# Node one-hots for eight tiles of edges in one bf16 VectorE instruction, tile index innermost

## The chip, the cores and the metric

One core of a Trainium2 chip runs the whole program. The metric is the device time of one execution in microseconds (us), as a median of runs. Engines are TensorE (PE, with its weight loads PEld), VectorE (DVE), ScalarE (ACT), GpSimd (POOL) and SyncE (SP, which issues most of the transfers).

## The reference

Four blocks follow each other on x, 256 nodes x 512 features, each of the form x = x + block(layernorm(x)): a graph convolution, a small table-like block, a message-passing block over 8192 edges, and a mixture of experts. The change touches only the adjacency matrix of the first one:

```python
src, dst = edge_index                      # 8192 int32 indices each, 0..255
adj = jnp.zeros((256, 256))
adj = adj.at[src, dst].set(1.0)
adj = adj.at[dst, src].set(1.0)
adj = adj + jnp.eye(256)
deg = jnp.sum(adj, axis=1)
dinv = 1.0 / jnp.sqrt(deg)
adj = adj * dinv[:, None] * dinv[None, :]
x = x + adj @ (layernorm(x) @ weight) + bias
```

## The kernel before, in words

The 8192 edges form 64 tiles of 128 edges, one edge per partition, and the tiles form 8 chunks of 8 (CT = 8, NT = 64, N = 256 nodes, NC = 2 halves of the nodes). `onehots_of` (line 1209) runs on VectorE. For each tile and each end of the edge, one `tensor_scalar` compares a row of the numbers 0 to 255 (`iota_bf`) with the index of each partition's edge (`idx_cols`, float32): 128x256 bf16 out, `oh_s` for the sources and `oh_d` for the destinations, 16 instructions per chunk. There are two buffers by parity of the chunk, so chunk c waits until chunk c-2 has been counted. The semaphore `onehots` rises after each half chunk.

`count` (line 813) runs on TensorE: per tile and half of the nodes one matmul with `oh_s` as weights (128 columns) and `oh_d` as moving operand (256 columns), 16 matmuls per chunk, all accumulated in the PSUM tensor pa. After 8 chunks pa holds how often each pair (source, destination) occurs. VectorE copies it (`counts`, line 1238), TensorE transposes it, VectorE adds both, clips to 1 and adds the identity (`adj`), sums (`deg`), and GpSimd takes the power -1/2 (`dinv`, line 423).

The order on each engine is written out by hand. TensorE puts other work between the chunks: transposes of edge attributes after chunk 1 and 4 (line 787), transposes of xn after chunk 2 (line 774), the low parts of edge attributes after 3 and 5 (line 809), halves of the product with the first weight after 3 and 4 (line 825). VectorE has the first layer norm between chunk 0 and 1 (lines 1190 to 1195). ScalarE, in this order, has the parts of edge attributes (lines 482, 488), then the high parts of three weights (lines 507 to 512), then `y0_hi` (line 517), the rows scaled by dinv, which the convolution (line 868) needs. All later stages depend on it: two more norms, zT, the node products (line 897), storing them, and the gathers of GpSimd that feed the message loop.

Ahead of the first chunk VectorE makes its constants: `iota_row`, `iota_bf`, `node_id`, `ramp`, then from the transposed indices in PSUM `idx_rows` and `idx_cols` (lines 1200 to 1206). `idx_cols` is also used later by `dst_onehots` in the message loop.

Of the kernel before, what the change touches and what calls it, by code (L numbers as in the profile page):

```python
# [7 lines left out]
BF16 = mybir.dt.bfloat16  # L8
I32 = mybir.dt.int32
U32 = mybir.dt.uint32  # L10
ALU = mybir.AluOpType
# [3 lines left out]
P = 128  # L15
# [5 lines left out]
def gnn_ffn_stack(nc, x, src, dst, edge_attr, w0, b0, w1, b1, w2, b2, w3, b3, w4, b4, gamma1, beta1,  # L21
                  wg, bg, fw1, fb1, fw2, fb2, gamma2, beta2, out):
    N, D = x.shape
    E, EA = edge_attr.shape
    NC, DC = N // P, D // P
    NT = E // P
# [3 lines left out]
    CT = 8  # L30
# [11 lines left out]
    with ExitStack() as ctx:  # L42
# [5 lines left out]
        cursor = [(nc.sbuf_base + 31) // 32 * 32]  # L48

        def sb(name, shape, dt):  # L50
            size = 4 if dt in (F32, F32R, I32, U32) else 2
            for n in shape[1:]:
                size *= n
            t = nc.alloc_sbuf_tensor_at(name, shape, dt, offset=cursor[0])
            cursor[0] += (size + 31) // 32 * 32
            return t
# [2 lines left out]
        zeros_pp = sb("zeros_pp", [P, P], F32)  # L59
        iota_i = sb("iota_i", [P, N], I32)  # L60
        iota_row = sb("iota_row", [P, N], F32)
        iota_bf = sb("iota_bf", [P, N], BF16)
        node_i = sb("node_i", [P, NC], I32)
        node_id = sb("node_id", [P, NC], F32)
        minus_half = sb("minus_half", [P, NC], F32)
        idx_cols = sb("idx_cols", [P, 2, NT], F32)
# [20 lines left out]
        rows_at = cursor[0]  # L87
# [37 lines left out]
        deg = sb("deg", [P, NC], F32)  # L125
        dinv = sb("dinv", [P, NC], F32)
        x1 = sb("x1", [P, NC, D], F32)
        y1 = sb("y1", [P, NC, D], F32)
        ohT = nc.alloc_sbuf_tensor_at("ohT", [P, 2, NC, SE], F32R, offset=cursor[0] - 2 * NC * D * 4)
        flags = sb("flags", [P, 5, NC], F32)  # L130
# [9 lines left out]
        xn_shift = sb("xn_shift", [P, NC], F32)  # L140
        x2_scale = sb("x2_scale", [P, NC], F32)
        x2_shift = sb("x2_shift", [P, NC], F32)
        w1c_raw = nc.alloc_sbuf_tensor_at("w1c_raw", [P, D], F32, offset=rows_at + 2 * DC * D * 4 + 4 * P * 4)
        assert max(cursor[0], edge_end) <= nc.sbuf_usable_end, (cursor[0], edge_end)

# [1 line left out]

        zT_hi = nc.alloc_sbuf_tensor_at("zT_hi", [P, DC, N], F32R, offset=xin_at)

        oh_s = nc.alloc_sbuf_tensor_at("oh_s", [P, 2, CT, N], BF16, offset=rows_at)  # L150
        oh_d = nc.alloc_sbuf_tensor_at("oh_d", [P, 2, CT, N], BF16, offset=rows_at + 2 * CT * N * 2)
        minus_eye = nc.alloc_sbuf_tensor_at("minus_eye", [P, 2, P], F32R, offset=ohd_at)
        minus_raw = nc.alloc_sbuf_tensor_at("minus_raw", [P, 2, P], F32, offset=ohd_at + 2 * P * 4)
        xs_hi = nc.alloc_sbuf_tensor_at("xs_hi", [P, NC, D], F32R, offset=over + DC * SE * 4)
# [79 lines left out]
        pa, pb, pc, pg = (ctx.enter_context(nc.psum_tensor(n, [P, 2, 512], F32)) for n in ("pa", "pb", "pc", "pg"))  # L234
# [15 lines left out]
        def l2_banks(s, half):  # L250
# [13 lines left out]
        consts, idx_f_ready, idxT_ps, dve_link, onehots, counted = map(sem, (  # L264
            "consts", "idx_f_ready", "idxT_ps", "dve_link", "onehots", "counted"))
# [506 lines left out]
        def _(pe):  # L772
            def transposed(dest, source, rows_in):
                return pe.transpose(dest, source, ident[0:rows_in, 0:rows_in])  # L774
# [4 lines left out]
            for k in range(2):  # L779
                last = transposed(pc[:, 0, k * NT:(k + 1) * NT], idx_f[:, k, :], NT)  # L780
# [31 lines left out]

            def count(c, parity, start, stop):
                for t in range(CT):
                    if t % (CT // 2) == 0:

                        pe.wait_ge(onehots, 2 * c + t // (CT // 2) + 1)
                    for k in range(NC):
                        last = pe.matmul(pa[:, k, 0:N], oh_s[:, parity, t, k * P:(k + 1) * P], oh_d[:, parity, t, :],
                                         start=start and t == 0, stop=stop and t == CT - 1)  # L820
                last.then_inc(counted, 1)

# [8 lines left out]
            for c in range(NCH):  # L831
# [3 lines left out]
                elif c == 2:  # L835
                    pe.wait_ge(xn_ready, NC)
                    for n in range(NC):
                        for k in range(DC):
                            last = transposed(pg.rearrange("p b (k n) -> p (b k) n", n=N)[:, k, n * P:(n + 1) * P],
                                              xn[:, n, k * P:(k + 1) * P], P)  # L840
# [13 lines left out]
            for k in range(NC):  # L854
                for j in range(NC):
                    last = transposed(pg[:, 0, k * N + j * P:k * N + (j + 1) * P], counts[:, j, k * P:(k + 1) * P], P)
# [7 lines left out]
            for k in range(NC):  # L864
                pe.wait_ge(y0_lo_ready, k + 1)
                for n in range(NC):
                    for part in (y0_hi, y0_lo):
                        last = pe.matmul(pa[:, n, :], adj[:, k, n * P:(n + 1) * P], part[:, k, :],
                                         start=k == 0 and part is y0_hi, stop=k == NC - 1 and part is y0_lo)
# [8 lines left out]
            for n in range(NC):  # L878
                pe.wait_ge(z_ready, n + 1)
                for k in range(DC):  # L880
                    last = transposed(pc[:, n, k * P:(k + 1) * P], z[:, n, k * P:(k + 1) * P], P)
                last.then_inc(zT_ps, 1)
            ea_raw_part(7)
            for g, dest in enumerate((pa, pg)):
# [5 lines left out]
                for n in range(NC):  # L890
# [3 lines left out]
                    at = slice(n * P, (n + 1) * P)  # L894
                    for k in range(DC):
                        for a, b in ((zT_hi, w1_hi), (zT_hi, w1_lo), (zT_lo, w1_hi)):
                            last = pe.matmul(dest[:, n, :], a[:, k, at], b[:, g, k, :],  # L897
                                             start=k == 0 and a is zT_hi and b is w1_hi, stop=k == DC - 1 and a is zT_lo)
# [157 lines left out]
            for n in range(NC):  # L1056
# [4 lines left out]
                for k in range(DC):  # L1061
                    last = transposed(pb[:, n, k * P:(k + 1) * P], agg[:, n, k * P:(k + 1) * P], P)
# [5 lines left out]
            for c in range(DC):  # L1068
                for k in range(DC):
                    for a, b in ((w3b_hi, aggT_hi), (w3b_lo, aggT_hi), (w3b_hi, aggT_lo)):  # L1070
                        last = pe.matmul(uT_ps(c), a[:, k, c * P:(c + 1) * P], b[:, k, :], start=False,
                                         stop=k == DC - 1 and b is aggT_lo)
# [8 lines left out]
            for k in range(DC):  # L1081
                pe.wait_ge(u_lo, k + 1)
                for n in range(NC):
                    for a, b in ((uT_hi, w4_hi), (uT_hi, w4_lo), (uT_lo, w4_hi)):
                        last = pe.matmul(pg[:, n, :], a[:, k, n * P:(n + 1) * P], b[:, k, :],
                                         start=False, stop=k == DC - 1 and a is uT_lo)
# [4 lines left out]
            for n in range(NC):  # L1091
                pe.wait_ge(tok_ready, n + 1)
                for k in range(DC):
                    last = transposed(pc[:, n, k * P:(k + 1) * P], tok[:, n, k::DC], P)
# [3 lines left out]
            for n in range(NC):  # L1098
                pe.wait_ge(tokT_ready, n + 1)
                for k in range(DC):  # L1100
                    last = pe.matmul(pa[:, n, 0:EX], tokT[:, k, n * P:(n + 1) * P], wg_sb[:, k, :], start=k == 0, stop=k == DC - 1)
# [45 lines left out]
            for n in range(NC):  # L1147
                last = transposed(pc[0:EX, 0, n * P:(n + 1) * P], gates[:, n, :], P)
# [30 lines left out]
        def _(dve):  # L1179
            linked = [0]  # L1180

            def link(ins):

                linked[0] += 1
                ins.then_inc(dve_link, 1)
                dve.wait_ge(dve_link, linked[0])
# [11 lines left out]
            dve.tensor_copy(idx_f[:, :, :], idx_i[:, :, :]).then_inc(idx_f_ready, 1)  # L1198
            dve.wait_ge(consts, 5)
            dve.tensor_copy(iota_row[:, :], iota_i[:, :])  # L1200
            dve.tensor_copy(iota_bf[:, :], iota_i[:, :])
            dve.tensor_copy(node_id[:, :], node_i[:, :])
            link(dve.tensor_copy(ramp[:, :, :, :], ramp_i[:, :, :, :]))
            dve.wait_ge(idxT_ps, 1)
            dve.tensor_copy(idx_rows[:, :, :], pc[:, 0, 0:2 * NT].rearrange("p (k t) -> p k t", k=2)).then_inc(idx_rows_ready, 1)
            link(dve.tensor_copy(idx_cols[:, :, :], pc[:, 0, 0:2 * NT].rearrange("p (k t) -> p k t", k=2)))


            def onehots_of(c, parity, first=False):
                if not first:  # L1210

                    dve.wait_ge(counted, c - 1)
                for t in range(CT):
                    for dest, k in ((oh_s, 0), (oh_d, 1)):
                        at = c * CT + t
                        last = dve.tensor_scalar(dest[:, parity, t, :], iota_bf[:, :], idx_cols[:, k, bass.ds(at, 1)], None, ALU.is_equal)  # L1216
                    if t % (CT // 2) == CT // 2 - 1:
                        last.then_inc(onehots, 1)

            def onehot_pair(i):  # L1220
                onehots_of(2 * i, 0)
                onehots_of(2 * i + 1, 1)

            onehots_of(0, 0, True)
            dve.wait_ge(ld_x, 16)
            layer_norm_moments(xin, 0)
# [21 lines left out]
            for c in range(NC):  # L1248

                last = dve.tensor_tensor(x1[:, c, :], xin[:, c, :], b0_rows[:, :], ALU.add)  # L1250
# [16 lines left out]
            for c in range(NC):  # L1267
                last = dve.scalar_tensor_tensor(out=x1[:, c, :], in0=pa[:, c, :], scalar=dinv[:, c:c + 1], in1=x1[:, c, :],
                                                op0=ALU.mult, op1=ALU.add)
# [5 lines left out]
            for c in range(NC):  # L1275
                last = dve.tensor_scalar(y1[:, c, 0:160], x1[:, c, 0:160], moments[:, 1, c, 0:1], rstd[:, 1, c:c + 1],
                                         ALU.subtract, ALU.mult)
# [56 lines left out]
            for which in range(2):  # L1334
                for k in range(NC):
                    last = dve.tensor_scalar(ohT[:, which, k, :], idx_first[:, which, :], node_id[:, k:k + 1], None, ALU.is_equal)
# [223 lines left out]
            for c in range(NC):  # L1560
                last = dve.tensor_tensor(x2[:, c, :], x2[:, c, :], beta1_rows[:, :], ALU.add)
# [40 lines left out]
            for c in range(NC):  # L1602
                last = dve.tensor_tensor(logits[:, c, :], pa[:, c, 0:EX], bg_rows[:, :], ALU.add)
# [5 lines left out]
            for c in range(NC):  # L1609
                last = dve.tensor_scalar(probs[:, c, :], probs[:, c, :], small[:, 3, c:c + 1], None, ALU.mult)  # L1610
            link(last)
            for c in range(NC):
                last = dve.max(top[:, c, :], probs[:, c, :])
            link(last)
            for c in range(NC):
                last = dve.max_index(top_at[:, c, :], top[:, c, :], probs[:, c, :])
            link(last)
            link(dve.tensor_copy(top_atf[:, :, :], top_at[:, :, :]))
            for c in range(NC):
                last = dve.tensor_scalar(chosen[:, c, :], iota_row[:, 0:EX], top_atf[:, c, 0:1], None, ALU.is_equal)  # L1620
            link(last)
            for c in range(NC):
                last = dve.scalar_tensor_tensor(out=chosen[:, c, :], in0=iota_row[:, 0:EX], scalar=top_atf[:, c, 1:2],
                                                in1=chosen[:, c, :], op0=ALU.is_equal, op1=ALU.add)
# [81 lines left out]
```

## Time and profile before

| | |
|---|---|
| median of 3 runs | 553.72 us (553.27 to 555.93) |
| the profiled execution | 558.49 us, its span 556.7 us |
| TensorE busy | 514.8 us, 92% |
| VectorE busy | 444.6 us, 80% |
| ScalarE busy | 382.5 us, 69% |
| GpSimd busy | 170.7 us, 31% |

All rows come from the one profiled execution. Times in them count from the start of its span. The busy time of an engine adds up instructions that may overlap a little; the distance between two starts tells what an instruction costs its engine in a row of equal ones. PEclk is the granted TensorE clock as a share of full speed, so 1.00 is 2.4 GHz and 0.50 is 1.2 GHz.

### The profile page before, as it was taken

How to read it: one execution, taken by the hardware profiler on the slowest of the kernel's cores; microseconds unless marked ns; L12 is line 12 of the kernel's file. 1: busy time of each engine (PE TensorE's matmuls, PEld its weight loads, DVE VectorE, ACT ScalarE, POOL GpSimd, SP SyncE). 2: the span in 40 equal slices, each digit the busy share in tenths (PEclk: the TensorE clock that was granted, in tenths of full speed). 3: DMA queues.
4: the chain of work that ended last, by engine and by line, in shares of the span. 5: the costliest groups of instructions: out<-in, count | busy, mean ns of one | idle time of the engine just before them, and what ended most of it. 6: DMA issues, size and time to landing. Idle time of an engine off the chain costs nothing.

```text
span 556.7 us, 7172 instructions
## 1 busy us (share of the span) xinstructions
PE 514.8 (92%) x2561; PEld 422.1 (76%) x2561; DVE 444.6 (80%) x706; ACT 382.5 (69%) x407; POOL 170.7 (31%) x148
## 2 busy tenths in 40 slices
PE   4988986989999999999999999999898399999995
PEld 2765765868888888888888888888776277888884
DVE  7977556389789988988988998898887868765675
ACT  1478546299789989999998999999885414333430
POOL 2023388361553563574465456100000200000001
PEclk9997897889999999999999999999999769999999
DMA  8930165331422432342342243106008835555301
GB/s 229 297 84 2 38 191 173 127 113 40 151 75 83 145 105 72 125 132 62 108 151 70 88 144 95 57 1 245 1 0 261 270 94 152 189 171 196 124 1 39
DMA packets 38703, 65.42 MB, mean 118 GB/s; under 512 B 11348, under 2 KB 19800, under 8 KB 38680
## 3 DMA queue, kind: packets, MB, share of 16 engines
q1 hardware_dynamic: 29080, 33.66, 19.5%
q0 software_dynamic: 9600, 31.46, 18.8%
q8 instruction: 13, 0.21, 0.2%
q14 instruction: 10, 0.08, 0.1%
HBM read 63.54 MB, written 1.57 MB: 117 GB/s over the span
## 4 chain that ended last, share of the span: by engine, by line
PE 76%; DVE 11%; ACT 4%; issue 4%; POOL 3%; DMA 1%; DVEq 0%; SPq 0%; POOLq 0%
PE pc L953 27%; PE pg L965 9%; PE pg L1137 8%; PE pb L934 5%; PE pb L1113 4%; PE pa L934 4%; PE pa L1113 4%; POOL edge_rows L447 3%; PE pb L920 2%; PE pa L920 2%; PE pc L774 2%; PE pa L897 1%; DVE oh_d L1216 1%; DVE oh_s L1216 1%; PE pb L1015 1%
## 5 line engine op out<-in xcount | busy, mean ns | idle before, releaser
L447 POOL DMA_INDIRECT edge_rows<-xs_rows,idx_rows x60 | 83.7, 1395 | 123.0 <-PE pa L934 98.9
L953 PE MATMUL pc<-w_hi,h_hi 128*128 128x512 f32 x232 | 92.9, 400 | 2.4 <-DVE pre L1401 2.4
L953 PE MATMUL pc<-w_hi,h_lo 128*128 128x512 f32 x232 | 91.2, 393 | 0.0
L953 PE MATMUL pc<-w_lo,h_hi 128*128 128x512 f32 x232 | 91.0, 392 | 0.0
L580 ACT ACTIVATE t<-t 128x1024 f32<-128x1024 f32 x62 | 65.6, 1058 | 14.6 <-DVE t L1361 13.6
L447 POOL DMA_INDIRECT edge_rows<-xd_rows,idx_rows x60 | 65.6, 1094 | 18.3 <-issue 18.3
L582 ACT ACTIVATE t<-t 128x1024 f32<-128x1024 f32 x62 | 65.8, 1061 | 2.0
L467 POOL TENSOR_TENSOR rstd<-var_eps,minus_half 128x1 f32<-128x1 f32 x6 | 4.9, 810 | 197.9 <-DVE var_eps L1568 197.9
L953 PEld LDWEIGHTS pc<-w_hi,h_hi 128*128 128x128 f32 x232 | 44.3, 191 | 11.4 <-issue 2.8
L1401 DVE TENSOR_TENSOR pre<-pc,b_rows 128x512 f32<-128x512 f32 x58 | 37.2, 683 | 18.7 <-PE pc L953 18.7
L953 PEld LDWEIGHTS pc<-w_hi,h_lo 128*128 128x128 f32 x232 | 44.0, 190 | 9.4
L953 PEld LDWEIGHTS pc<-w_lo,h_hi 128*128 128x128 f32 x232 | 44.2, 191 | 8.7
L1367 DVE SCALAR_TENSOR_TENSOR t<-t,pre 128x1024 f32<-128x1024 f32 x30 | 36.6, 1220 | 14.9 <-ACT t L582 14.9
L1357 DVE TENSOR_SCALAR t<-t 128x1024 f32<-128x1024 f32 x62 | 43.8, 707 | 4.7 <-ACT t L557 4.5
L965 PE MATMUL pg<-m_lo,ohd 128*128 128x512 f32 x120 | 46.7, 390 | 0.0
L965 PE MATMUL pg<-m_hi,ohd 128*128 128x512 f32 x120 | 46.7, 389 | 0.0
L569 ACT ACTIVATE t<-pre 128x1024 f32<-128x1024 f32 x30 | 31.6, 1053 | 19.0 <-DVE pre L1401 19.0
L1392 DVE TENSOR_TENSOR m_lo<-t,m_hi 128x1024 fp32r<-128x1024 f32 x30 | 36.7, 1223 | 6.5 <-ACT m_hi L596 6.5
L1361 DVE SCALAR_TENSOR_TENSOR t<-t 128x1024 f32<-128x1024 f32 x32 | 39.2, 1225 | 1.1
L1387 DVE TENSOR_TENSOR h_lo<-t,h_hi 128x1024 fp32r<-128x1024 f32 x32 | 37.7, 1217 | 1.1 <-ACT h_hi L589 1.1
L596 ACT ACTIVATE m_hi<-t 128x1024 fp32r<-128x1024 f32 x30 | 31.8, 1061 | 6.9 <-DVE t L1367 6.1
L751 ACT ACTIVATE gT_hi<-pc 128x1024 fp32r<-128x1024 f32 x7 | 7.2, 1024 | 42.1 <-PE pc L774 42.1
(332 smaller groups left out, 1201.3 us busy)
## 6 DMA issues: line engine op xcount, KB each, us to landing
fw_raw<-in_L_ffn_W_dram SPq DMA_DIRECT2D x16, 1024.0 KB, 7.7
w_sb<-in_L_gnn_W_dram SPq DMA_DIRECT2D x2, 2048.0 KB, 10.5
fb_rows<-in_L_ffn_b_dram SPq DMA_DIRECT2D x8, 256.0 KB, 5.9
ea_raw<-in_edge_attr_dram SPq DMA_DIRECT2D x8, 128.0 KB, 5.0
w_sb<-in_L_gnn_weight_dram SPq DMA_DIRECT2D x1, 1024.0 KB, 7.8
w_raw<-in_L_gnn_W_dram SPq DMA_DIRECT2D x1, 1024.0 KB, 7.9
w_sb<-in_L_gnn_W_dram SPq DMA_DIRECT2D x1, 1024.0 KB, 11.4
edge_rows<-xs_rows,idx_rows POOLq DMA_INDIRECT x60, 3.9
```

Of the source, the lines that this page charges most:

```text
L447: pool.indirect_dma_start(edge_rows[:, s % 2, which, t, :], None, (xs_rows, xd_rows)[which][:, :], bass.IndirectOffsetOnAxis(idx_rows[:, w ...
L580: act.activation(t[:, half], t[:, half], ACT.Ln, bias=1.0 if square_here else 2.0).then_inc(layer["ln"], 1)
L582: act.activation(t[:, half], t[:, half], ACT.Exp, scale=-1.0).then_inc(layer["r"], 1)
L934: last = pe.matmul(dest[:, t * P:(t + 1) * P], edge_rows[:, parity, which, t, cols], ident[:, :], start=False, stop=which == 1 and t == TP ...
L953: last = pe.matmul(dest[:, j, :], a[:, parity, k, at], b[:, k, :], start=n == 0, stop=n == 3 * DC - 1)
L965: last = pe.matmul(pg[:, n, :], ohd[:, parity, 2 * half + j, n * P:(n + 1) * P], part[:, half, j, :], start=first and half == 0 and j == 0 ...
L1113: last = pe.matmul(dest[:, n, :], a[:, k, at], b[:, parity, :, k, :], start=k == 0 and a is tokT_hi and b is fw1_hi, stop=k == DC - 1 and ...
L1137: last = pe.matmul(pg[:, n, :], a[:, k, at], b[:, parity, k, :], start=False, stop=final and k == HC // P - 1 and a is lo)
L1357: dve.tensor_scalar(t[:, half], t[:, half], EXP_CAP, None, ALU.min).then_inc(layer["cap"], 1)
L1361: dve.scalar_tensor_tensor(out=t[:, half], in0=t[:, half], scalar=2.0, in1=t[:, half], op0=ALU.add, op1=ALU.mult).then_inc(layer["square"], 1)
L1387: dve.tensor_tensor(h_lo[:, parity, 2 * half:2 * half + 2, :], t1[:, half], h_hi[:, parity, 2 * half:2 * half + 2, :].bitcast(F32), ALU.su ...
L1401: dve.tensor_tensor(pre2[:, half, j, :], source[:, j, :], b2_rows[:, :], ALU.add).then_inc(l2["pre"], 1)
```

## The change

The row of node numbers is replaced by `iota_rep`, a bf16 tensor in which each number stands eight times in a row (made once, 2048 elements per partition, in the memory of `y1`, which is used later). The indices are also kept as `idx_bf` in bf16. One `tensor_tensor` per end of the edge and chunk compares `iota_rep` with the chunk's eight indices, repeated for each node. The one-hot tensors change their layout from (tile, node) to (node, tile): the tile is innermost. The matmuls are the same in number and size, but both operands take every eighth element. The semaphore rises once per chunk.

```diff
-        iota_bf = sb("iota_bf", [P, N], BF16)
+        y1_at = cursor[0]
         y1 = sb("y1", [P, NC, D], F32)
+        iota_rep = nc.alloc_sbuf_tensor_at("iota_rep", [P, N, CT], BF16, offset=y1_at)
+        idx_bf = sb("idx_bf", [P, 2, NT], BF16)
-        oh_s = nc.alloc_sbuf_tensor_at("oh_s", [P, 2, CT, N], BF16, offset=rows_at)
-        oh_d = nc.alloc_sbuf_tensor_at("oh_d", [P, 2, CT, N], BF16, offset=rows_at + 2 * CT * N * 2)
+        oh_s = nc.alloc_sbuf_tensor_at("oh_s", [P, 2, N, CT], BF16, offset=rows_at)
+        oh_d = nc.alloc_sbuf_tensor_at("oh_d", [P, 2, N, CT], BF16, offset=rows_at + 2 * CT * N * 2)
             def count(c, parity, start, stop):
                 for t in range(CT):
-                    if t % (CT // 2) == 0:
-                        pe.wait_ge(onehots, 2 * c + t // (CT // 2) + 1)
+                    if t == 0:
+                        pe.wait_ge(onehots, c + 1)
                     for k in range(NC):
-                        last = pe.matmul(pa[:, k, 0:N], oh_s[:, parity, t, k * P:(k + 1) * P], oh_d[:, parity, t, :],
+                        last = pe.matmul(pa[:, k, 0:N], oh_s[:, parity, k * P:(k + 1) * P, t], oh_d[:, parity, :, t],
                                          start=start and t == 0, stop=stop and t == CT - 1)
-            dve.tensor_copy(iota_bf[:, :], iota_i[:, :])
+            dve.tensor_copy(iota_rep[:, :, :], iota_i[:, :].unsqueeze(2).broadcast_to((P, N, CT)))
-            link(dve.tensor_copy(idx_cols[:, :, :], pc[:, 0, 0:2 * NT].rearrange("p (k t) -> p k t", k=2)))
+            link(dve.tensor_copy(idx_bf[:, :, :], pc[:, 0, 0:2 * NT].rearrange("p (k t) -> p k t", k=2)))
+            dve.tensor_copy(idx_cols[:, :, :], pc[:, 0, 0:2 * NT].rearrange("p (k t) -> p k t", k=2))
-                for t in range(CT):
-                    for dest, k in ((oh_s, 0), (oh_d, 1)):
-                        at = c * CT + t
-                        last = dve.tensor_scalar(dest[:, parity, t, :], iota_bf[:, :], idx_cols[:, k, bass.ds(at, 1)], None, ALU.is_equal)
-                    if t % (CT // 2) == CT // 2 - 1:
-                        last.then_inc(onehots, 1)
+                for dest, k in ((oh_s, 0), (oh_d, 1)):
+                    of_chunk = idx_bf[:, k, bass.ts(c, CT)].unsqueeze(1).broadcast_to((P, N, CT))
+                    last = dve.tensor_tensor(dest[:, parity, :, :], iota_rep[:, :, :], of_chunk, ALU.is_equal)
+                last.then_inc(onehots, 1)
```

## Rows read from the trace of the kernel before

**Rows 1.** The page, part 1: engine, busy us (share), instructions

```profile
PE 514.8 (92%) x2561; PEld 422.1 (76%) x2561; DVE 444.6 (80%) x706; ACT 382.5 (69%) x407; POOL 170.7 (31%) x148
```

**Rows 2.** The chain that ended last, in order: start us, us, what

```profile
19.73 1.05 PE pa L819 x8
...
23.79 1.75 PE pa L819 x16
...
27.69 1.75 PE pa L819 x16
...
39.29 0.70 ACT y_hi L517
```

**Rows 3.** Timeline of VectorE: start us, us, engine, line, operation, count

```profile
4.20 0.28 DVE L1201 CAST iota_bf<-iota_i 128x256 bf16<-128x256 int32 x1
4.40 0.15 DVE L1202 CAST node_id<-node_i 128x2 f32<-128x2 int32 x1
...
5.30 0.29 DVE L1216 TENSOR_SCALAR oh_s<-iota_bf,idx_cols 128x256 bf16<-128x256 bf16 x1
5.51 0.28 DVE L1216 TENSOR_SCALAR oh_d<-iota_bf,idx_cols 128x256 bf16<-128x256 bf16 x1
...
8.45 1.28 DVE L1190 BATCH_NORM_STATS2 stats<-xin 128x6 f32<-128x512 f32 x2
...
10.12 0.28 DVE L1216 TENSOR_SCALAR oh_s<-iota_bf,idx_cols 128x256 bf16<-128x256 bf16 x1
...
32.55 0.28 DVE L1216 TENSOR_SCALAR oh_d<-iota_bf,idx_cols 128x256 bf16<-128x256 bf16 x1
```

**Rows 4.** Timeline of TensorE in the counting stage

```profile
7.02 3.60 PE L819 MATMUL pa<-oh_d,oh_s 128*128 128x256 bf16 x16 [2.35 <-DVE oh_d L1216]
11.83 3.60 PE L819 MATMUL pa<-oh_d,oh_s 128*128 128x256 bf16 x16 [1.21 <-DVE oh_d L1216]
...
15.97 1.91 PE L819 MATMUL pa<-oh_d,oh_s 128*128 128x256 bf16 x16
...
19.73 0.77 PEld L819 LDWEIGHTS pa<-oh_d,oh_s 128*128 128x128 bf16 x8 [0.38 <-DVE oh_d L1216]
...
30.47 3.67 PE L819 MATMUL pa<-oh_d,oh_s 128*128 128x256 bf16 x32
```

**Rows 5.** Windows: stretch, length, busy of each engine (count), PEclk, DMA share, GB/s

```profile
16.00:34.20 18.20, 18.03 (x130) 13.29 (x127) 16.33 (x84) 8.77 (x12) 0.00 (x0) 1.00 0.96 247
...
54.70:56.50 1.80, 1.76 (x9) 1.77 (x10) 0.44 (x1) 1.73 (x4) 1.28 (x1) 0.50 0.00 0
...
444.50:447.00 2.50, 2.11 (x8) 1.46 (x8) 1.20 (x3) 0.64 (x2) 0.66 (x1) 0.50 0.01 4
```

**Rows 6.** Timeline of all engines behind the last chunk

```profile
34.18 0.69 DVE L1238 COPY counts<-pa 128x512 f32<-128x512 f32 x1 [1.34 <-PE pa L819]
...
37.35 1.91 ACT L512 ACTIVATE w_hi<-w_raw 128x2048 fp32r<-128x2048 f32 x1
...
37.91 1.08 POOL L423 TENSOR_TENSOR dinv<-deg,minus_half 128x2 f32<-128x2 f32 x1 [26.88 <-DVE deg L1246]
```

**Rows 7.** Groups of VectorE instructions, shapes apart: busy us, mean ns, idle before

```profile
L1357 DVE TENSOR_SCALAR t<-t 128x1024 f32<-128x1024 f32 x62 | 43.8, 707 | 4.7 <-ACT t L557 4.5
L1387 DVE TENSOR_TENSOR h_lo<-t,h_hi 128x1024 fp32r<-128x1024 f32 x32 | 37.7, 1217 | 1.1 <-ACT h_hi L589 1.1
...
L1352 DVE TENSOR_TENSOR w_lo<-w_raw,w_hi 128x2048 fp32r<-128x2048 f32 x1 | 2.3, 2280 | 0.0
```

**Rows 8.** Timeline of TensorE in a run of float32 matmuls

```profile
74.74 0.40 PE L927 MATMUL pa<-ohT,xs_hi 128*128 128x512 f32 x1
74.97 0.40 PE L927 MATMUL pa<-ohT,xs_lo 128*128 128x512 f32 x1
```

**Rows 9.** Weight loads of two transposes: count, ns min/median/max, first and last start

```profile
L774 PEld LDWEIGHTS pc<-ident,z x8: 182/230/231, 54.7 to 56.1; 128*128 128x128 f32 x8
...
L774 PEld LDWEIGHTS pc<-ident,tok x8: 196/223/231, 444.8 to 446.3; 128*128 128x128 f32 x8
```

## The prediction

> **What bounds the stage now.** I read the page first: over the whole span TensorE is the busiest engine and VectorE the next [rows 1]. An average says nothing about a change that touches only the first 34 us, so I went to the chain of work that ended last, in order of time, cut to the first 40 us. From 19.73 us it runs through TensorE: the rest of chunk 3 to 20.78, counting chunks of 1.75 us (16 matmuls, 0.109 us apart) from 23.79 and 27.69, and between them edge-attribute transposes and the product with the first weight, then through ScalarE's conversions of weights to the first scaled rows y_hi at 39.29 [rows 2]. Before 19.73 the same chain is all one-hot instructions of VectorE. The timeline of VectorE gives their prices: the first starts at 5.30, the next 0.20 later, the last ends near 32.8; 128 instructions at 0.196 us are 25.1 us [rows 3]. The timeline of TensorE shows the two sides of the handover: the counting matmuls of chunks 0 and 1 take 3.60 us each (0.213 apart, the pace of the lower of the two clock levels, though the clock column says 1.00 there), from 15.97 on a chunk takes 1.75 to 1.9 [rows 4]. From 16.0 to 34.2 TensorE is busy 18.03 of 18.20 us, VectorE 16.33 [rows 5]. So from 16 us on the counting stage is bound by TensorE; VectorE, two buffers ahead, holds it up once more (0.38 us at 19.73) [rows 4]. The last chunk ends at 34.14, counts start at 34.18, dinv ends at 38.99, and y_hi waits 0.3 us longer only because ScalarE's weight conversions end at 39.26 [rows 2, 6].
>
> **The change, part by part.**
>
> VectorE, one-hots. 128 small instructions become 16 of 128x2048 with two tensor inputs. No row shows this form in bf16. Its bounds [rows 7]: two tensor inputs of 1024 four-byte elements take 1217 ns, of 2048 take 2280 ns, so about one element per cycle. If two bf16 elements pass per cycle the new one takes about 1.22 us, start to start 1.13; if one, 2.28 and about 2.2. I take 1.13. The same rows show that packing is possible with one tensor input: 1024 four-byte elements in 707 ns, two per cycle. A chunk is then ready 2.35 us after its start (now 3.2), and the sum is 18.1 us in place of 25.1. The Trainium skill (VectorE: DVE Perf Modes, the perf-mode tier table) gives two-tensor operations on bf16 in SBUF twice the rate; by it the fast value holds, and no run here shows it yet.
>
> VectorE, start. The cast of 256 indices (next start 0.20 us later [rows 3]) becomes one of 2048 elements: 1.14 at two per cycle, up to 2.2 at one. I take +0.94. idx_cols is now also copied after a new copy idx_bf, +0.2. The first one-hot starts at about 6.4 in place of 5.30.
>
> TensorE, start. Counting could begin after four tiles (7.02); now it waits for the whole chunk: 6.43 + 2.35, so 8.85. Chunk 0 at 0.213 per matmul ends at 12.3. The layer-norm block between chunks costs VectorE 1.67 us [rows 3], so chunk 1 is ready at 12.7 (now its first half at 11.8). Chunk 1 ends at 16.2 in place of 15.3: +0.9. What hides chunk 0's late start is that TensorE was idle from 10.62 to 11.83 anyway.
>
> TensorE, reads. This is the part that the description leaves out. Both operands are now read with a step of eight bf16 elements, 16 bytes between neighbours, in place of side by side. What rows show of fetching: float32 matmuls of 512 columns start 0.23 us apart at full clock, four columns to 16 bytes, so 16 bytes per 1.8 ns [rows 8]; today's counting fetches 16 bytes per 3.4 ns (eight columns in 0.109 x 8 / 256). At its full pace the changed matmul would need a new 16 bytes for every column, each 0.42 ns: four times faster than any row shows. The weight loads have a near relative: the transposes of tok load weights with a step of 16 bytes, and take 223 ns against 230 for z side by side [rows 9], but both at a granted clock of 0.50 [rows 5], with 1.7 ns per column. That says a step of 16 bytes is free at 1.7 ns per column and nothing about 0.42. Bounds per matmul of 256 columns: 0.109 us (free) and 256 x 1.7 = 0.43 us. Between them lies 0.213, the spacing of the same matmul when it takes columns at half rate [rows 4]. I take that: it is the nearest row of this very instruction, and twice as fast per fetch as rows 8. The weight load (128 columns) is half as long and stays under the matmul.
>
> The Trainium skill (Advanced Engine Details and Errata, SBUF Cachelines) speaks against the change: SBUF is read in 16-byte lines, and a read that gets a new line for each access pays. By it an estimate would be the same half rate or worse, where free reads would leave the sum near zero.
>
> **The sum** (full-rate chunk 1.75, slow chunk 16 x 0.213 = 3.41). Chunks 0 and 1 already run at 3.41. Chunk 1 ends at 16.2; transposes 0.6; chunk 2 to 20.2; 0.9; chunk 3 to 24.5; then the work between chunks as now, 3.0 (20.78 to 23.79), 2.15 (25.54 to 27.69) and 1.0 (29.44 to 30.47) [rows 2, 4]: chunk 4 to 30.9, chunk 5 to 36.5, chunks 6 and 7 to 44.5. VectorE keeps ahead: chunk c starts when c-2 is counted and needs 2.35, less than any 3.41. Six chunks at +1.66 are +10.0, the late chunk 1 +0.9, the stall at 19.7 -0.4: counting ends +10.4. ScalarE's conversions, behind chunk 5 only, shift by 7.0 and end at 46.3; dinv ends at 49.4. So y_hi, at 39.29 now, comes at 49.4: **+10.1 us**, with dinv as its new releaser. Everything up to the gathers follows y_hi (convolution, norms, zT, products), and GpSimd's w_lo is queued behind dinv; no transfer is late, since none but the stores of results is still to come in that stretch. Against the profiled execution (span 556.7, time 558.49) this is 568.6; the median of the runs is 4.8 lower than that execution, 553.72, so I forecast 563.8. The case's own range is 562 to 566: the transposes of z and the first products now run at clock 0.50 [rows 5], and a shifted pattern could gain or lose about 2 us.
>
> **Rivals.**
>
> Free reads (not slower). If the stride costs nothing, chunks 2 to 7 keep 1.75 and the chain stays TensorE's. Only the start counts: +0.9 if chunk 1 runs at half pace, -0.9 if the clock has risen by then. For: the weight loads of tok. Against: the factor four. Time 552.8 to 554.6. It decides as soon as a matmul costs under about 0.13 us.
>
> The 7 us that VectorE saves reach the end. If TensorE only followed VectorE, the last one-hot would be ready at 26.3, counting end near 28.2, 5.9 us earlier: 547.8. Against: TensorE's 18.03 of 18.20 us. Even with every chunk at full pace from the start, chunk 3 waits for its one-hots until 17.8 and ends 1.0 us earlier than now. Nearly excluded.
>
> One element per cycle in the comparison. A chunk costs VectorE 4.4; from 6.4, with the layer norm, the last is ready at 43.3, counting ends at 45.2 to 46.9, +11 to +13: 565 to 567, whatever the reads cost. For: the broadcast operand, eight indices read again for each node. Against: its inner step is one element.
>
> Dearer fetches. At 0.43 us per matmul a chunk takes 6.8; counting runs on end from 8.85 with about 7.7 us of other work and ends near 71: 590.6. At 0.32 us it is about 577.
>
> **Chances and range.** Half-rate reads 0.48; free reads 0.20; one element per cycle 0.12; dearer than half rate 0.15; VectorE's saving passed on 0.05. The range leaves out the last two (0.20): 552.5 to 568. Half a per cent is 2.8 us, about what can be told from no change. Faster by more: 0.05; within: 0.19 (free reads but for a slip in the clock); slower: 0.76.
>
> **What would show it.** Duration and spacing of the counting matmuls from 16 us on: near 0.38 us long and 0.213 apart if right, 273 ns and 0.109 if reads are free. One-hot instructions: 16, near 1.22 us; 2.28 means the other rival. Counts starting at 44.5; TensorE first busy on them at 8.85; y_hi released by GpSimd's dinv, ScalarE idle some 3 us before it. From y_hi to the end the trace should be that of now, 10 us later. The prediction is wrong if the counting matmuls keep their spacing, if it goes past 0.25 us, or if a clock drop opens in the stage.

## The result: 604.85 us, 9.2% slower, and the profile after

The median of 4 runs is 604.85 us (603.99 to 605.44) against 553.85 (553.27 to 555.93) before: ratio 1.0917, 95% interval 1.0891 to 1.0943. That is 51.0 us more, where 10.1 were forecast. The profiled execution after took 605.31 us, its span 603.4. The profiled execution before was 4.6 us above its own median, so spans differ by 46.7 only; the difference is in later stages and is told below.

The page after, parts 1 and 2: busy us of each engine, then the granted clock in 40 slices of 15 us (its first slices read full speed where the spacings below show half pace):

```profile
PE 561.2 (93%) x2561; PEld 428.6 (71%) x2561; DVE 439.4 (73%) x595; ACT 382.5 (63%) x407; POOL 170.8 (28%) x148
...
PEclk9997558897999999999999999999999968999999
```

TensorE is busy 46.4 us longer with the same 2561 instructions [rows 1], VectorE 5.2 us less. Groups after, shapes apart, in the first 85 us (busy us, mean ns, idle before):

```profile
L821 PE MATMUL pa<-oh_d,oh_s 128*128 128x256 bf16 x128 | 59.7, 638 | 4.3 <-DVE oh_d L1218 4.3
L827 PE MATMUL pc<-w_sb,xnT 128*128 128x512 f32 x10 | 9.2, 1069 | 0.0
...
L1218 DVE TENSOR_TENSOR oh_s<-iota_rep,idx_bf 128x2048 bf16<-128x2048 bf16 x8 | 9.8, 1224 | 40.9 <-PE pa L821 40.9
L1218 DVE TENSOR_TENSOR oh_d<-iota_rep,idx_bf 128x2048 bf16<-128x2048 bf16 x8 | 9.7, 1218 | 0.0
```

VectorE does what was hoped: a comparison of 2048 bf16 elements takes 1.22 us, the time that 1024 float32 elements took in the kernel before [rows 7]. But a counting matmul takes 638 ns. The chain after, in order of time, shows how far apart they start (16 matmuls are one chunk):

```profile
6.35 1.13 DVE oh_s L1218
7.49 1.14 DVE oh_d L1218
...
8.68 14.86 PE pa L821 x32
23.53 0.85 PE pb L789 x4
24.39 7.30 PE pa L821 x16
31.68 1.71 PE pg L776 x8
33.39 7.29 PE pa L821 x16
40.68 0.85 PE pb L789 x4
41.54 1.15 PE pb L811 x2
42.68 3.71 PE pc L827 x4
46.39 7.31 PE pa L821 x16
...
67.21 14.79 PE pa L821 x32
...
83.89 5.75 PE pc L827 x8
...
90.50 1.92 PE pa L870 x8
```

A chunk takes 7.30 us, 0.457 per matmul, or 1.78 ns for each of its 256 columns; before, 1.75 us and 0.109 [rows 2, 4]. The second thing to see: the work between the chunks is also slower. From the chain of the kernel before:

```profile
21.88 1.91 PE pc L825 x4
...
25.54 0.44 PE pb L787 x4
```

Four transposes now take 0.85 in place of 0.44, four matmuls of the product with the first weight 3.71 in place of 1.91. TensorE runs most of the work between the chunks at half pace. Behind the last chunk (timeline of all engines):

```profile
82.02 0.69 DVE L1239 COPY counts<-pa 128x512 f32<-128x512 f32 x1 [14.29 <-PE pa L821]
...
83.68 5.95 PE L827 MATMUL pc<-w_sb,xnT 128*128 128x512 f32 x8
...
86.21 1.08 POOL L425 TENSOR_TENSOR dinv<-deg,minus_half 128x2 f32<-128x2 f32 x1 [74.20 <-DVE deg L1247]
...
87.32 0.69 ACT L519 ACTIVATE y_hi<-pc,dinv 128x512 fp32r<-128x512 f32 x1 [11.38 <-POOL dinv L425]
...
89.67 0.69 ACT L519 ACTIVATE y_hi<-pc,dinv 128x512 fp32r<-128x512 f32 x1 [1.66 <-PE pc L827]
```

counts starts at 82.02, 47.8 us later than before [rows 6]. These 47.8 are: 128 matmuls in 58.6 us where two chunks of 3.4 and six of 1.75 took 17.3, +41.3; the work between them 14.5 in place of 8.0, +6.5; the late start at 8.68, +1.7, against about 1.7 of waits for VectorE that are gone. The second half of y_hi then waits for the product with the first weight, 5.95 us at half pace (3.60 before), another +1.6 or so: the first layer output x starts at 92.44, before at 42.98, +49.5. dinv releases only the first half of y_hi. The chain that ended last runs from counts through TensorE's own queue (the product at 83.89, the convolution L870 at 90.50), not through dinv.

From x on the two traces do the same work, and their distance goes 49.1 (store of xs, 66.58 to 115.64), 48.0 (transposes of tok), 46.7 (end). The execution before was a long one: its first 24 expert matmuls took 7.97 us, after 6.70. Against the trace of e8 below, whose x starts at 43.04 as late as before and whose span is 552.9, the distance is 49.4 at x and 50.5 at the end, near the 51.0 of the medians.

### The profile page after: what moved, and what is told of

Same layout as the page of the kernel before. It is cut to its first block, busy times and chain, and to the rows that moved or that the text cites. A ratio compares the mean times of both kernels' runs of the same rounds, so it can differ in the third digit from the quotient of the medians.

```text
span 603.4 us, 7005 instructions
## 1 busy us (share of the span) xinstructions
PE 561.2 (93%) x2561; PEld 428.6 (71%) x2561; DVE 439.4 (73%) x595; ACT 382.5 (63%) x407; POOL 170.8 (28%) x148
## 4 chain that ended last, share of the span: by engine, by line
PE 81%; DVE 8%; issue 3%; POOL 3%; ACT 2%; DMA 1%; DVEq 0%; SPq 0%; POOLq 0%
PE pc L955 25%; PE pa L821 10%; PE pg L967 8%; PE pg L1139 7%; PE pb L936 4%; PE pb L1115 4%; PE pa L936 4%; PE pa L1115 4%; POOL edge_rows L449 3%; PE pb L922 2%; PE pc L827 2%; PE pa L922 2%; PE pc L776 2%; PE pa L899 1%; PE pb L1017 1%
## 5 line engine op out<-in xcount | busy, mean ns | idle before, releaser
L449 POOL DMA_INDIRECT edge_rows<-xd_rows,idx_rows x60 | 64.1, 1068 | 18.3 <-issue 18.3
L821 PE MATMUL pa<-oh_d,oh_s 128*128 128x256 bf16 x128 | 59.7, 638 | 4.3 <-DVE oh_d L1218 4.3
L821 PEld LDWEIGHTS pa<-oh_d,oh_s 128*128 128x128 bf16 x128 | 18.7, 147 | 43.6 <-issue 39.1
L967 PE MATMUL pg<-m_hi,ohd 128*128 128x512 f32 x120 | 46.7, 389 | 0.0
L967 PE MATMUL pg<-m_lo,ohd 128*128 128x512 f32 x120 | 46.7, 389 | 0.0
L1218 DVE TENSOR_TENSOR oh_s<-iota_rep,idx_bf 128x2048 bf16<-128x2048 bf16 x8 | 9.8, 1224 | 40.9 <-PE pa L821 40.9
```

The costliest lines, as they stand in the source:

```text
L449: pool.indirect_dma_start(edge_rows[:, s % 2, which, t, :], None, (xs_rows, xd_rows)[which][:, :], bass.IndirectOffsetOnAxis(idx_rows[:, w ...
L821: last = pe.matmul(pa[:, k, 0:N], oh_s[:, parity, k * P:(k + 1) * P, t], oh_d[:, parity, :, t], start=start and t == 0, stop=stop and t == ...
L967: last = pe.matmul(pg[:, n, :], ohd[:, parity, 2 * half + j, n * P:(n + 1) * P], part[:, half, j, :], start=first and half == 0 and j == 0 ...
```

## Experiments

Theory M: a matmul that takes its moving operand with a step pays a fixed time per fetch, here 1.78 ns per column, whatever the clock; e4, e5 and e9 ask whether a fetch is 16 bytes. Rivals: theory W, the stepped weight load; theory C, two cycles per column at a clock that happens to be at half. Each run is compared with the kernel before, on the same chip.

**e1 and e2: which operand.**

```diff
 e1: weights stepped, moving operand side by side
+ last = pe.matmul(pa[:, k, 0:N], oh_s[:, parity, k * P:(k + 1) * P, t], oh_d[:, parity, t, :], ...)
 e2: weights side by side, moving operand stepped
+ last = pe.matmul(pa[:, k, 0:N], oh_s[:, parity, t, k * P:(k + 1) * P], oh_d[:, parity, :, t], ...)
 both: the stepped operand by one tensor_tensor per chunk, the other by eight tensor_scalar
```

> Edit: only the weights (oh_s, one tensor_tensor per chunk) keep the tile innermost; the moving operand oh_d is made as before, eight tensor_scalar per chunk, its columns side by side. Theory M (the step of the moving operand costs a fixed time per column, 0.457 us / 256 = 1.8 ns): counting matmuls return to 0.109 apart at full clock, counting ends near 34 to 35 us, time 553 to 556. Theory W (the step of the weights holds up each load and so each matmul): 0.457 apart as with the change, time about 604. Theory C (every stepped read costs two cycles, on either operand, and the clock stays at half): between, 0.2 apart or more, 563 or more.

> Edit: the mirror image: only the moving operand oh_d has the tile innermost, the weights oh_s are side by side. Theory M: as the change, 0.457 us apart, 603 to 606 us. Theory W: as before the change, 0.109 apart, 553 to 556. If both operands share the cost, each of the two kernels lies between 554 and 604 and their excesses add up to about 51 us.

Measured: e1 556.29 us, ratio 1.0043 (1.0016 to 1.0071); e2 605.15, 1.0905 (1.0877 to 1.0932). The tile views (count, ns min/median/max), e1 and then e2:

```profile
L822 PEld LDWEIGHTS pa<-oh_d,oh_s x128: 140/144/171, 9.4 to 34.5; 128*128 128x128 bf16 x128
L822 PE MATMUL pa<-oh_d,oh_s x128: 272/273/433, 9.4 to 34.6; 128*128 128x256 bf16 x128
```

```profile
L822 PE MATMUL pa<-oh_d,oh_s x128: 610/632/637, 9.4 to 81.4; 128*128 128x256 bf16 x128
```

The moving operand is the whole cost that the time shows. The stepped weight load does get longer, 144 ns where the side-by-side one has a median of 98 before, but it is loaded under the matmul: with full pace and no wait for VectorE, matmuls are again 0.109 apart (a chunk from 24.05 to 25.80). With both operands stepped they are 0.457 apart, with the moving one alone 0.452. Theory W falls. e1 starts counting at 9.39 in place of 7.02, since chunk 0 waits for a whole chunk of both kinds. In its trace that leaves x 0.4 us later than before (43.41 against 42.98). The medians are 2.0 apart, as four of e1's ten executions took 558.9 to 560.4 us; what sets those apart stays open.

**e3 and e10: which clock.**

```diff
 e3: chunks 0 to 3 as before the change, 4 to 7 as with it (e10: the other way round)
+ s_t, d_t = ((oh_s_old[:, parity, t, at_k], oh_d_old[:, parity, t, :]) if c < 4 else
+             (oh_s[:, parity, at_k, t], oh_d[:, parity, :, t]))
```

> Edit: chunks 0 to 3 as before the change, chunks 4 to 7 as with it, so that the stepped matmuls start when TensorE has run at its full pace (0.109 us per matmul) for some 8 us. Theory M (1.8 ns per column whatever the clock): 0.457 apart from the first matmul of chunk 4 on, four chunks at 7.3 in place of 1.75, so about +22 us and some more for the work between at half pace: 576 to 580. Theory C (two cycles per column; 0.457 came from half clock times two): 0.213 to 0.23 apart at the start of chunk 4, 1.66 to 2 us more per chunk, 560 to 565 if the clock holds, and a jump to 0.457 inside the stage where it falls.

> Edit: the mirror of e3: chunks 0 to 3 as with the change, 4 to 7 as before it. If the half pace of the other TensorE work comes from the stepped matmuls (few columns per time), it ends some us after chunk 3: chunks 5 to 7 at 0.109 per matmul, and the excess over before is 4 x 7.3 less 2 x 3.4 + 2 x 1.75, about 19 us, plus 2 to 4 of half-pace work: 575 to 579. If TensorE stays at half pace to the end of the stage whatever it does: chunks at 0.213, 585 or more.

Measured: e3 582.62 us, ratio 1.0504 (1.048 to 1.0529); e10 577.87, 1.0417 (1.0388 to 1.0445). Timeline of TensorE in e3, where the stepped chunks begin at 26.30:

```profile
21.54 1.92 PE L827 MATMUL pa<-oh_d_old,oh_s_old 128*128 128x256 bf16 x16
23.29 0.60 PE L792 MATMUL pb<-ident,ea_raw 128*128 128x128 f32 x4
...
24.48 1.98 PE L833 MATMUL pc<-w_sb,xnT 128*128 128x512 f32 x4
26.30 7.50 PE L827 MATMUL pa<-oh_d,oh_s 128*128 128x256 bf16 x16
33.63 1.03 PE L792 MATMUL pb<-ident,ea_raw 128*128 128x128 f32 x4
34.46 2.51 PE L833 MATMUL pc<-w_sb,xnT 128*128 128x512 f32 x4
36.81 7.49 PE L827 MATMUL pa<-oh_d,oh_s 128*128 128x256 bf16 x16
...
46.23 14.84 PE L827 MATMUL pa<-oh_d,oh_s 128*128 128x256 bf16 x32
```

Windows of e3 (last columns: granted clock, DMA share, GB/s):

```profile
28.00:30.00 2.00, 2.00 (x6) 0.62 (x5) 0.00 (x0) 0.00 (x0) 0.00 (x0) 1.00 1.07 203
...
34.00:36.00 2.00, 2.00 (x7) 1.17 (x6) 2.00 (x2) 1.18 (x2) 0.00 (x0) 0.57 0.01 3
...
38.00:40.00 2.00, 2.00 (x6) 0.60 (x5) 0.00 (x0) 0.00 (x0) 0.00 (x0) 1.00 0.00 0
...
50.00:56.00 6.00, 6.00 (x15) 1.93 (x14) 0.00 (x0) 5.00 (x3) 0.00 (x0) 0.50 0.00 0
```

TensorE comes in at full pace (the product before takes 1.98), and the stepped chunk still takes 7.3. The chunk from 36.81 has a granted clock of 1.00 up to 42, the two from 46.23 have 0.50: 0.457 and 0.458 per matmul. So 0.457 is not half clock times two; theory C falls. It is not the traffic of transfers either: their share is 1.07 under the first of these chunks and 0.00 under the others. The clock is a consequence. Under the stepped matmuls it falls to 1.2 GHz near 32 us, is back at 2.4 from 36 to 42, and falls again to stay at 0.50; the transposes at 33.63 take 1.03 us in place of 0.60. In all of these windows PE is busy without a gap. e10, on the TensorE timeline, shows the way back:

```profile
43.06 3.78 PE L833 MATMUL pc<-w_sb,xnT 128*128 128x512 f32 x4
46.63 2.61 PE L827 MATMUL pa<-oh_d_old,oh_s_old 128*128 128x256 bf16 x16
49.08 0.60 PE L792 MATMUL pb<-ident,ea_raw 128*128 128x128 f32 x4
```

The time of e10 is inside the 575 to 579 forecast for it. Once the matmuls are side by side again (from 40.95 no stepped one runs), chunk 4 goes over to full pace halfway. The clock column reads 1.00 there throughout; in the first slices of these traces it misses a half pace that the spacings show, as in rows 4. e3 came 2.6 us above the range of theory M. On the timelines its convolution starts 28.0 us later than before (68.82 against 40.81): 22.3 from four chunks at 7.33 in place of 1.75; 2.7 because its first half runs later (the fifth chunk starts at 26.30, before at 23.63), which the forecast left out; 1.9 from half-pace work between the chunks and 1.1 behind them.

**e4, e5 and e9: how the price goes with the step.**

```diff
 G = 4 (e4), G = 2 (e5); e5 also with the semaphore per half chunk and iota_rep of [P, N, 2]
+ oh_s = ... [P, 2, CT // G, N, G] ...
+ of_group = idx_bf[:, k, bass.ds(c * CT + g * G, G)].unsqueeze(1).broadcast_to((P, N, G))
+ last = dve.tensor_tensor(dest[:, parity, g], iota_rep[:, :, 0:G], of_group, ALU.is_equal)
 e9: both parities in a node's row
+ oh_s = ... [P, N, 2, CT] ...
```

> Edit: four tiles innermost in place of eight: four tensor_tensor of 128x1024 per chunk, both operands of the matmuls read with a step of 8 bytes. Theory M with a price per 16 bytes fetched: two columns share a fetch, so half of 0.457, about 0.23 us per matmul: counting ends about 13 us later than before, 565 to 568. Theory C (only a step of 16 bytes or more pays): 0.109 at full clock, counting ends near 34 to 35 us, 553 to 556. A price per stepped column whatever the step: 604.

> Edit: two tiles innermost (eight tensor_tensor of 128x512 per chunk, iota_rep of 512 elements, the semaphore per half chunk as before the change); both matmul operands are read with a step of 4 bytes. Theory M with a price per 16 bytes fetched (0.457 us for 256 fetches): four columns share a fetch, 0.457 / 4 = 0.114 us per matmul, hardly above the 0.109 of side-by-side columns: counting ends near 34.5 us, time 553.5 to 555.5. A price for any step of two elements or more: 0.23 or 0.46 apart, 567 or 604.

> Edit: the change, with the two parities side by side in each node's row ([P, N, 2, CT]), so that both operands are read with a step of 32 bytes and VectorE writes rows of 16 bytes with gaps of 16. Theory M with a price per 16 bytes fetched: a column costs one fetch as with a step of 16 bytes, 0.457 us per matmul and 603 to 606 us. If the price goes on rising with the step: 0.9 us per matmul and about 660. VectorE's 1.22 us per instruction should stay if its writes come in whole rows of 16 bytes.

Measured: e4 566.98 us, ratio 1.0227 (1.0201 to 1.0253); e5 554.73, 1.0003 (0.9983 to 1.0023); e9 605.2, 1.091 (1.0885 to 1.0935). The last two chunks in e4 and in e5, from the timelines of TensorE:

```profile
38.93 7.52 PE L821 MATMUL pa<-oh_d,oh_s 128*128 128x256 bf16 x32
```

```profile
30.11 3.80 PE L821 MATMUL pa<-oh_d,oh_s 128*128 128x256 bf16 x32
```

And the third chunk in e9:

```profile
24.60 7.67 PE L821 MATMUL pa<-oh_d,oh_s 128*128 128x256 bf16 x16
```

The last matmul's own length stands beyond its start, so 32 spacings are 7.52 less about 0.18: 0.230 us apart in e4, 0.113 in e5. With a step of 16 bytes it is 0.457, with 32 bytes (e9) 0.469. So:

| step, bytes | columns per 16 bytes | spacing, us | ns per 16 bytes |
|---|---|---|---|
| 2 (before) | 8 | 0.109 | 3.4 |
| 4 (e5) | 4 | 0.113 | 1.77 |
| 8 (e4) | 2 | 0.230 | 1.80 |
| 16 (the change) | 1 | 0.457 | 1.78 |
| 32 (e9) | 1 | 0.469 | 1.83 |

From four columns per fetch down the price is one fetch of 16 bytes, about 1.8 ns. With eight columns per fetch (before) the fetches are not what bounds the matmul: 0.109 us is the time of its 256 columns. At a step of 32 bytes it is still one fetch per column, 3% dearer: counting ends 1.2 us later than with 16, which the medians (605.2 and 604.85) can't tell apart. Steps beyond 32 bytes were not tried. The 1.78 fits rows of the kernel before too: float32 matmuls of 512 columns 0.2275 apart (5.46 us for 24 on the chain before) fetch 128 x 16 bytes, 1.78 ns each. With steps of 8 bytes TensorE stays at full pace: in e4 four transposes take 0.62 us all through the stage.

**e6: the same instruction, written side by side for TensorE.**

```diff
- last = dve.tensor_tensor(dest[:, parity, :, :], iota_rep[:, :, :], of_chunk, ALU.is_equal)
+ last = dve.tensor_tensor(dest[:, parity, :, :].rearrange("p t n -> p n t"), iota_rep[:, :, :], of_chunk, ALU.is_equal)
```

> Edit: the tensor_tensor of the change stays (16 instructions), but its output goes to the tile-outermost tensors, so VectorE writes with a step of 512 bytes and TensorE reads side by side. Theory M (only the matmul reads cost time): matmuls 0.109 apart. If VectorE then writes one element per cycle, 2.2 us per instruction, 4.4 per chunk: it becomes the bound, the last one-hots ready at 43 us, 563 to 567; if it keeps 1.22 us, 553 to 556; if each write of another 16 bytes costs it more than one cycle, over 570.

Measured: 678.23 us, ratio 1.2222 (1.2193 to 1.2252). Timeline of VectorE:

```profile
6.29 9.23 DVE L1218 TENSOR_TENSOR oh_s<-iota_rep,idx_bf 128x2048 bf16<-128x2048 bf16 x1
15.13 9.46 DVE L1218 TENSOR_TENSOR oh_d<-iota_rep,idx_bf 128x2048 bf16<-128x2048 bf16 x1
```

Moving the step from TensorE's reads to VectorE's writes is worse: 9.46 us for 2048 elements, 4.6 ns each, 7.8 times 1.22. That is the third case of the forecast, over 570. The bound is VectorE: TensorE's matmuls wait for it for 112.5 us. Between these waits TensorE is at half pace, so a chunk takes 3.59 us (0.213 per matmul), and this run does not show the 0.109 of theory M. Eight tiles innermost cost either the reader or the writer; two (e5) cost neither.

**e7 and e8: does a faster VectorE help once TensorE starts at full pace?** The kernel of e5 (e7) and the kernel before (e8) with 22 transposes of the identity into a free PSUM bank from 1.52 us on.

```diff
+ for _ in range(12):
+     transposed(pb[:, 1, 0:P], ident[:, :], P)
  pe.wait_ge(idx_f_ready, 1)
  ...
  last.then_inc(idxT_ps, 1)
+ for _ in range(10):
+     transposed(pb[:, 1, 0:P], ident[:, :], P)
```

> Edit: the kernel of step 4 bytes, and 12 + 10 transposes of the identity into an unused PSUM bank ahead of and behind the index transposes, so that TensorE is busy from 1.5 to 7 us. If its pace rises before chunk 0, chunks 0 and 1 are counted at 0.114 in place of 0.213 and VectorE's one-hots (about 2.6 us per chunk in place of 3.1) set chunks 1 to 3: 1 to 2 us less than before, 551.5 to 553. If the saving is lost behind TensorE's order as the prediction had it: 553.5 to 555.

> Edit: the kernel before with the same 22 transposes of the identity. If TensorE's half pace in chunks 0 and 1 is what held the start: VectorE's 3.1 us per chunk bound chunks 1 to 3, counting ends 0.5 to 1 us earlier, 552.5 to 553.5. If not, no change.

Measured: e7 554.5 us, ratio 0.9999 (0.9983 to 1.0015); e8 554.69, 1.0014 (0.9992 to 1.0036). Timeline of TensorE in e7:

```profile
6.96 1.08 PE L825 MATMUL pa<-oh_d,oh_s 128*128 128x256 bf16 x8 [1.11 <-DVE oh_d L1223]
8.29 1.08 PE L825 MATMUL pa<-oh_d,oh_s 128*128 128x256 bf16 x8 [0.26 <-DVE oh_d L1223]
11.31 3.49 PE L825 MATMUL pa<-oh_d,oh_s 128*128 128x256 bf16 x16 [1.93 <-DVE oh_d L1223]
```

Chunk 0 is counted at full pace, but behind the wait for chunk 1 the pace is down again, and chunk 1 costs 3.49. The copy of the counts, which starts at 34.18 before [rows 6], in e5, e8 and e7:

```profile
33.94 0.69 DVE L1241 COPY counts<-pa 128x512 f32<-128x512 f32 x1 [1.93 <-PE pa L821]
```

```profile
34.25 0.69 DVE L1242 COPY counts<-pa 128x512 f32<-128x512 f32 x1 [1.35 <-PE pa L823]
```

```profile
33.38 0.69 DVE L1245 COPY counts<-pa 128x512 f32<-128x512 f32 x1 [1.93 <-PE pa L825]
```

A faster VectorE alone (e5) brings 0.2 us and a full-pace start alone (e8) nothing, since in e8 TensorE then waits for the one-hots of chunks 0 to 3. Both together (e7) bring 0.8, and y_hi comes at 38.36 in place of 39.29. These are single traces. The ratio of e7, 0.9983 to 1.0015, can't tell 0.8 us from nothing, and the 551.5 to 553 forecast for a risen pace did not come. No version tried beats the kernel before by more than the measurement.

## Why the prediction was wrong, point by point

**The stage is bound by TensorE from 16 us on.** Nearly right. The chain before runs through VectorE up to 19.73 and through TensorE from there, and e7 shows that both set the first chunks. But what VectorE saves is worth at most 0.8 us of the stage, and nothing that the times of e5 and e7 show.

**VectorE's price.** Right: 1.22 us taken and measured, start to start 1.13; the cast of 2048 elements 1.21; chunk 0 handed over at 8.68, forecast 8.85 (its own sum, 6.43 + 2.35, gives 8.78). The rival of one element per cycle did not occur. The tier table of the Trainium skill (VectorE: DVE Perf Modes, the perf-mode tier table), by which two bf16 inputs go at twice the rate, agrees with this trace.

**The weight loads.** Right in effect: they get longer (144 ns against 98), and e1 shows that this stays under the matmuls.

**The moving operand's price: the step that failed.** The prediction bounded a matmul at 0.109 to 0.43 us and took 0.213, "the nearest row of this very instruction". Measured 0.457. The half-rate spacing of rows 4 is that of a slow clock; it says nothing of fetching. The rows that did speak of fetching, rows 8, gave 16 bytes per 1.8 ns, and I used them only as "no row shows faster". Taken as the limit, they give 256 x 1.78 ns = 0.456, what was measured. The correct reading was possible: those matmuls take 0.444 ns per column where the bf16 ones take 0.426, a small excess that e5 reproduces with bf16 columns at the same 16 bytes per four columns.

**Clock.** Missed. The sum took the work between the chunks at today's length, so it put a change of clock at nothing. With one column per 1.78 ns the clock falls to the lower level while the windows show PE busy all the time (e3). That cost 6.5 us between the chunks and about 1.6 behind them. The upper bound in my rival of dearer fetches, 590.6 us with a chance of 0.15, falls short of 604.85 for this reason and for 7.3 in place of 6.8 us per chunk.

**The sign and the path.** The sign is right: slower (0.76). The path is half right. dinv releases the first half of y_hi, ScalarE is idle before it (11.4 us, forecast 3), and everything behind it is later by nearly the same amount. But the second half waits 1.66 us for the product with the first weight, and the chain goes through that product and not through dinv. The range, 552.5 to 568, left out just the case that happened.

**Lines of 16 bytes.** The Trainium skill (Advanced Engine Details and Errata, SBUF Cachelines) says that a different 16-byte line for each access is paid for. The traces agree: 0.457 us with a new line per column, and 0.469 at twice the distance (e9), so it is the line and hardly the distance that counts. It also says that at least two hits on a line are needed to absorb the latency. Here two are not enough: with two columns per line (e4) a matmul takes 0.230 us in place of 0.109. Four are needed to come within 4% (e5).

## What to carry to other kernels

A layout is paid for by every engine that reads or writes it: before putting a new index innermost for one engine, price the moving operand of the matmuls at one fetch per 16 bytes touched, and take that price from any matmul in the trace that already fetches 16 bytes for few columns. If VectorE needs pairs for its double rate, two tiles innermost give it that, and leave the matmul four columns per 16 bytes at nearly no cost. A lighter load on the engine that isn't the bound buys little or nothing, and TensorE, busy but slowly fed, lost its clock besides.

## What the runs showed of the hardware that I had not expected

- The price of stepped reads that the time shows is on the moving operand only: 1.77 to 1.83 ns per 16 bytes for steps of 4 to 32 bytes (e5, e4, the change, e9), and with a step of 16 bytes the same at full and at half clock (e3). Weight loads with a step of 16 bytes take 144 ns against 98 and stay hidden (e1).
- Under matmuls whose moving operand has a step of 16 bytes TensorE's clock goes down although the trace shows no gap, at first only for some us (e3); with 8 bytes, at 0.230 us per matmul, it does not (e4).
- VectorE writing bf16 with a step of 512 bytes takes 4.6 ns per element (e6).
